# Second attention of a two-layer kernel: stacked query and key halves placed by DMAs through DRAM in place of products with a replication matrix

## The chip, the cores and the metric

One core of one Trainium2 chip runs the whole program. The metric is the device time of one execution in microseconds, and the number for the kernel before is the median of three runs.

## The reference, cut to what matters

The program is four residual steps on x of 8 x 256 x 512: an attention, a mixture of 64 experts, a second attention, a mixture of 8 experts. The change lies in the second attention, which has 32 heads of width 16 and, beside its own keys and values, those of a context:

```python
q = split_heads(h @ Wq); k = split_heads(h @ Wk); v = split_heads(h @ Wv)
q = q * cos + rotate_half(q) * sin
k = k * cos + rotate_half(k) * sin
w = softmax(maximum(q @ k.T * HD ** -0.5 + mask, FMIN))
a_k = split_heads(ctx @ Wk); a_v = split_heads(ctx @ Wv)
a_w = tanh(gate) * softmax(q @ a_k.T * HD ** -0.5)
x = x + tanh(g) * ((w @ v + a_w @ a_v) @ Wo)
```

## The kernel before, in words

`layer1_attention` (line 915) handles the 8 batches in turn. Each batch has a hand-over, in which queries, keys and values are made, and then a loop over 32 units (L1297 on TensorE), each a head pair and one of two blocks of 128 queries: score, maximum, exponential, norm, transpose, value product.

Queries and keys are each split into a high half, rounded to the float32r type, and a low half, the rest. A score is one product over 64 rows per head: four copies of 16 rows, so that high and low of the query meet high and low of the key. The tiles `qs` (128 x 16 x 256) and `ks` (128 x 16 x 512, own keys in the first 256 columns, context keys in the second) hold these stacked copies.

The hand-over of one batch, engine by engine:

- TensorE makes queries (`q_product`, L1250) and keys (L1256, L1338) while the loop before runs out. Then, in `batch` (L1268): the context keys (L1283), the stack of the queries (`stack(0)`, L1285), the values (L1287), the stack of the keys (`stack(1)`, L1289), the context values (L1291), the stack of the context keys (`stack(2)`, L1292). A stack is 16 matmuls of 128 x 512 with the replication matrix `rep` (L1277, L1278) into a ring of four PSUM banks.
- VectorE turns and splits queries and keys (`rotary`, L1126): shuffle, two products with `rope`, sum, high half, low half (L1139, which signals q_split or k_split). ScalarE (L1065) and VectorE (L1161) split the context keys, which frees `score[0]` for the context values (ak_split).
- ScalarE (L1055) and VectorE (L1155) copy the ring's banks into `qs` and `ks` in turn, 24 copies a batch, and ScalarE copies the values (L1058).
- SP's queue holds the loads of the phase (L1004 to L1009), then for each batch the context (L1012, after the context values of the batch before) and the mask (L1015).

The order on each engine is that of the program text, and semaphores tie the engines. The output products of batch b (L1264) run on TensorE in the first units of the loop of batch b + 1. The halves `high` and `low` lie in the memory of `probt`, which the loop writes.

Of the kernel before, what the change touches and what calls it, by code (L numbers as in the profile page):

```python
# [4 lines left out]
F32 = mybir.dt.float32  # L5
# [7 lines left out]
P = 128  # L13
# [901 lines left out]
def layer1_attention(nc, t, d):  # L915
# [11 lines left out]
    OS = NG // 2  # L927
    NR = 3 * NM * 4 // 2
    KT = 2 * ST
    SWAP = [i ^ (HD // 2) for i in range(32)]  # L930
    with ExitStack() as ctx:
# [5 lines left out]
        wo = ph.sb("wo", [P, NG, D])  # L937
        rope = ph.sb("rope", [P, 2, S])
        rep = ph.sb("rep", [P, 2, 2, 4, P], F32R)
        head_gate = ph.sb("head_gate", [P, NH // 2, 4])  # L940
# [14 lines left out]
        for p in range(2):  # L955
# [13 lines left out]
        out = ph.ps("out", [P, D])  # L969
        ring = [tps[:, 0, :], tps[:, 1, :], ot[:, :], out[:, :]]  # L970
        weights_in, ctx_in, mask_in, gates_ready, stats_ready, rstd_ready, xn_ready, xtp_ready, xt_ready = ph.sems(
            "weights_in ctx_in mask_in gates_ready stats_ready rstd_ready xn_ready xtp_ready xt_ready")
        q_done, k_done, ak_done, v_done, av_done, q_turned, k_turned, q_split, k_split, ak_high, ak_split, v_ready = ph.sems(
            "q_done k_done ak_done v_done av_done q_turned k_turned q_split k_split ak_high ak_split v_ready")
        rep_in, rep_ready, stack_done, stacked_act, stacked_dve = ph.sems("rep_in rep_ready stack_done stacked_act stacked_dve")
        score_ready, mask_used, top_ready, exp_ready, norm_ready, prob_ready, tps_ready, probt0_ready, probt1_ready, value_done = ph.sems(
            "score_ready mask_used top_ready exp_ready norm_ready prob_ready tps_ready probt0_ready probt1_ready value_done")
        ot_copied, out_ready, x_added, dve_step, pool_step, norm_seen, dve_seen = ph.sems("ot_copied out_ready x_added dve_step pool_step norm_seen dve_seen")
        block = ctx.enter_context(nc.Block())

        def stack_tiles(c):


            kind, m, a = c // 8, c // 4 % 2 * 2, c % 4
            dst = (qs[:, :, :], ks[:, :, 0:S], ks[:, :, S:2 * S])[kind]
            return kind, m, a, dst[:, 4 * m + a:4 * m + a + 5:4, :]

# [14 lines left out]
        @block.sync  # L1002
        def _(sp):
            for w, n in ((wq, "wq"), (wk, "wk"), (wv, "wv")):  # L1004
                sp.dma_start(w[:, :, :], d[n].rearrange("(c p) n -> p c n", p=P)).then_inc(weights_in, 16)
            sp.dma_start(wo[:, :, :], d["wo"]).then_inc(weights_in, 16)
            sp.dma_start(rope[:, :, :], d["rope"]).then_inc(weights_in, 16)
            sp.dma_start(probt[0][:, 0:2, :, :].rearrange("p a k s -> p (a k s)"), d["rep"]).then_inc(rep_in, 16)
            sp.dma_start(head_gate[:, :, :], d["head_gate"]).then_inc(weights_in, 16)  # L1009

            def load(b):
                sp.dma_start(cxt[:, :, :], d["ctx_t"][ds(b, 1), :, :].rearrange("o (c p) s -> p (o c) s", p=P)).then_inc(ctx_in, 16)  # L1012

            def load_mask(b):
                sp.dma_start(mask[:, :, :], d["mask"][ds(b, 1), :, :].rearrange("o (t p) k -> p (o t) k", p=P)).then_inc(mask_in, 16)  # L1015

            load(0)
            load_mask(0)
            with sp.Fori(1, B) as b:

                sp.wait_ge(av_done, b)
                load(b)
                sp.wait_ge(mask_used, b)
                load_mask(b)

        @block.gpsimd
# [14 lines left out]
        def _(act):  # L1041
# [10 lines left out]
            def batch(b, first=False, last=False):  # L1052
                def stack(c):
                    act.wait_ge(stack_done, NR * b + c + 1)
                    act.activation(stack_tiles(c)[3], ring[c % 4].rearrange("p (t s) -> p t s", s=S), ACT.Copy).then_inc(stacked_act, 1)  # L1055

                def values(k):
                    act.activation(vv[:, k, :, :], score[1 - k // ST][:, k % ST, :].rearrange("p (h d) -> p h d", d=HD), ACT.Copy).then_inc(v_ready, 1)  # L1058

                for c in range(0, 8, 2):  # L1060
                    stack(c)

                act.wait_ge(ak_done, b + 1)
                act.wait_ge(stack_done, NR * b + 8)
                act.activation(high[0][:, :, :], score[0][:, :, :].rearrange("p a (m s) -> p (a m) s", s=S), ACT.Copy).then_inc(ak_high, 1)  # L1065
                act.wait_ge(v_done, b + 1)
                for k in range(ST):
                    values(k)
                for c in range(8, 16, 2):
                    stack(c)  # L1070
                act.wait_ge(av_done, b + 1)
                for k in range(ST, KT):
                    values(k)
                for c in range(16, NR, 2):
                    stack(c)
                for i in range(NU + LT + 2):
# [31 lines left out]
        def _(dve):  # L1108
# [5 lines left out]

            dve.wait_ge(rep_in, 16)
            dve.tensor_copy(rep[:, :, :, :, :].rearrange("p a b c q -> p (a b c q)"), probt[0][:, 0:2, :, :].rearrange("p a k s -> p (a k s)")).then_inc(rep_ready, 1)
            dve.wait_ge(rep_ready, 1)
            dve.wait_ge(rstd_ready, 1)
# [7 lines left out]
            def rotary(b, step):  # L1126

                for n, done, raw_read, split in ((0, q_done, q_turned, q_split), (1, k_done, k_turned, k_split)):
                    dve.wait_ge(done, b + 1)
                    raw = score[n][:, :, :].rearrange("p a (m s) -> p (a m) s", s=S)  # L1130
                    cos = rope[:, 0, :].unsqueeze(1).to_broadcast([P, NM, S])
                    sin = rope[:, 1, :].unsqueeze(1).to_broadcast([P, NM, S])
                    dve.sem_inc(dve_seen, 1)
# [16 lines left out]
            def batch(b, first=False, last=False):  # L1150
                step = Serial(dve, dve_step, ROW_STATS + 1 + 8 + b * steps, steps - 8 if last else steps)

                def stack(c):
                    dve.wait_ge(stack_done, NR * b + c + 1)
                    dve.tensor_copy(stack_tiles(c)[3], ring[c % 4].rearrange("p (t s) -> p t s", s=S)).then_inc(stacked_dve, 1)  # L1155

                for c in range(1, 8, 2):
                    stack(c)

                dve.wait_ge(ak_high, b + 1)  # L1160
                dve.tensor_tensor(low[0][:, :, :], score[0][:, :, :].rearrange("p a (m s) -> p (a m) s", s=S), high[0][:, :, :].bitcast(F32), ALU.subtract).then_inc(ak_split, 1)  # L1161
                for c in range(9, NR, 2):
                    stack(c)

# [63 lines left out]
        def _(pe):  # L1228
            pe.wait_ge(weights_in, 6 * 16)

            def heads_by_position(psum, w, x):
# [36 lines left out]
            def batch(b, first=False, last=False):  # L1268
                def stack(kind):

                    for c in range(8 * kind, 8 * kind + 8):
                        if c >= 4:

                            pe.wait_ge((stacked_act, stacked_dve)[c % 2], NR // 2 * b + c // 2 - 1)
                        _, m, a, _ = stack_tiles(c)
                        n = kind % 2
                        pe.matmul(ring[c % 4], rep[:, min(kind, 1), 0, a, :], high[n][:, m:m + 2, :].rearrange("p m s -> p (m s)"), start=True, stop=False)  # L1277
                        pe.matmul(ring[c % 4], rep[:, min(kind, 1), 1, a, :], low[n][:, m:m + 2, :].rearrange("p m s -> p (m s)"), start=False, stop=True).then_inc(stack_done, 1)  # L1278


                pe.wait_ge(q_turned, b + 1)
                pe.wait_ge(ctx_in, 16 * (b + 1))
                heads_by_position(score[0], wk, cxt).then_inc(ak_done, 1)  # L1283
                pe.wait_ge(q_split, b + 1)
                stack(0)  # L1285
                pe.wait_ge(k_turned, b + 1)
                positions_by_head(score[1], wv, xt).then_inc(v_done, 1)  # L1287
                pe.wait_ge(k_split, b + 1)
                stack(1)  # L1289
                pe.wait_ge(ak_split, b + 1)  # L1290
                positions_by_head(score[0], wv, cxt).then_inc(av_done, 1)  # L1291
                stack(2)  # L1292

                pe.wait_ge(stacked_act, NR // 2 * (b + 1))
                pe.wait_ge(stacked_dve, NR // 2 * (b + 1))
                pe.wait_ge(v_ready, KT * (b + 1))
# [615 lines left out]
def build(nc, d):  # L1912
    d["slots"] = nc.dram_tensor("expert_slots", (SLOTS, D), F32, kind="Internal").ap()
    with ExitStack() as ctx:
        ph = Phase(nc, ctx, "g_")
        t = Shared()
        t.x = ph.sb("x", [P, TT, D])
        t.mv = ph.sb("mv", [P, TT, 2])
        t.vareps = ph.sb("vareps", [P, TT])
        t.rstd = ph.sb("rstd", [P, TT])  # L1920
        t.minus_half = ph.sb("minus_half", [P, TT])
        t.gates = ph.sb("gates", [P, 4])
        t.ident = ph.sb("ident", [P, P])
        t.before = ph.sb("before", [P, P])
        t.ones = ph.sb("ones", [P, P])
        t.mv_at = lambda i, k: t.mv[:, ds(i, 1), k:k + 1].rearrange("p o d -> p (o d)")
        t.rstd_at = lambda i: t.rstd[:, ds(i, 1)]
        load_constants(nc, t, d)
        layer0(nc, t, d)
        layer1_attention(nc, t, d)  # L1930
        moe1(nc, t, d)
# [72 lines left out]
```

## Time and profile before

| what | value |
|---|---|
| median of 3 runs | 3399.29 us (3397.94 to 3399.38) |
| span of the profiled execution | 3395.8 us |
| TensorE busy | 2849.8 us (84%) |
| VectorE, ScalarE, GpSimd busy | 1453.0, 1044.5, 855.5 us |
| mean granted TensorE clock | 0.935 of full speed |
| DMA over the span | 428.78 MB, mean 126 GB/s |

No time of its own is listed for the profiled execution beside its span, and the median of the three runs lies 3.5 us above this span. In the profile the second attention reaches from 1593 to about 2760 us. Times in rows are microseconds from the start of the span; a row of the timeline has the start, the duration, the engine, the line, what was written from what, and in brackets the idle time ahead of it with what ended it.

### The profile page before, as it was taken

To read this page: it belongs to the slowest core of one execution; us is meant where nothing else is said; L and a number is where in the kernel's file an instruction comes from. 1 tells how busy PE (TensorE), PEld (TensorE's weight loads), DVE (VectorE), ACT (ScalarE), POOL (GpSimd) and SP (SyncE) were. 2 spreads that over 40 slices of the span, in tenths; PEclk is the share of its full clock that TensorE was granted. 3 is DMA by queue.
4 is the path that set the end of the run, shared out by engine and by line. 5 is a ranking of instruction groups with operands and counts; after the bars stand their busy time and mean duration, and the time that the engine had idled before them with its cause. 6 is when DMAs were issued, how large, how long until landed. Compare 5 with 4: busy or idle time off the path is not lost. (4 is left out here: it accounts for less than half of the span.)

```text
span 3395.8 us, 49466 instructions
## 1 busy us (share of the span) xinstructions
PE 2849.8 (84%) x13414; PEld 1840.6 (54%) x13415; DVE 1453.0 (43%) x3968; ACT 1044.5 (31%) x3142; POOL 855.5 (25%) x1463
## 2 busy tenths in 40 slices
PE   5799989999999999800889889888898966899992
PEld 2354447777777777500554546545455544455551
DVE  4543111111111111144677685766857653233333
ACT  1120001111111111100467494774947641112220
POOL 0027500000000000175244261542625333000004
PEclk9989989999999999955899999999999985899996
DMA  5493336666666666456000000000000004244445
GB/s 209 175 412 151 146 110 226 227 203 230 213 225 216 206 217 219 151 168 200 9 5 7 11 5 8 5 7 11 2 10 5 1 2 157 102 167 161 151 161 161
DMA packets 143028, 428.78 MB, mean 126 GB/s; under 512 B 16248, under 2 KB 26744, under 8 KB 134528
## 3 DMA queue, kind: packets, MB, share of 16 engines
q1 hardware_dynamic: 88272, 265.39, 22.7%
q0 software_dynamic: 29760, 100.95, 9.3%
q10 hardware_dynamic: 24816, 60.30, 4.5%
q8 instruction: 82, 1.34, 0.2%
q14 instruction: 98, 0.80, 0.1%
HBM read 294.98 MB, written 131.60 MB: 126 GB/s over the span
## 5 line engine op out<-in xcount | busy, mean ns | idle before, releaser
L1038 POOL TENSOR_SCALAR q_prob<-q_prob,q_norm 128x256 f32<-128x256 f32 x1024 | 473.2, 481 | 670.4 <-DVE q_norm L1200 670.4
L300 PE MATMUL q_tps<-g_ident,q_prob 128*128 128x128 f32 x2048 | 275.6, 278 | 109.8 <-POOL q_prob L1038 90.8
L831 PE MATMUL e_po<-e_wd,e_h 128*128 128x512 f32 (+1 forms) x774 | 343.6, 593 | 1.8 <-issue 1.3
L300 PEld LDWEIGHTS q_tps<-g_ident,q_prob 128*128 128x128 f32 x2048 | 221.3, 141 | 181.8 <-POOL q_prob L1038 172.8
L816 PE MATMUL e_pg<-e_xt,e_wg 128*128 128x224 f32 (+6 forms) x1536 | 310.6, 345 | 1.2 <-DMA e_wd<-in_w_down 1.2
L819 PE MATMUL e_pu<-e_xt,e_wu 128*128 128x224 f32 (+6 forms) x1536 | 309.7, 345 | 0.0
L816 PEld LDWEIGHTS e_pg<-e_xt,e_wg 128*128 128x128 f32 (+1 forms) x1536 | 267.4, 181 | 44.4 <-issue 33.0
L731 ACT ACTIVATE e_sg<-e_pg 128x192 f32<-128x192 f32 (+6 forms) x192 | 66.7, 347 | 709.2 <-PE e_pg L816 386.5
L709 POOL DMA_DIRECT2D e_xs<-expert_slots x64 | 45.7, 713 | 924.7 <-PE e_tp L300 848.7
L773 DVE TENSOR_TENSOR e_h<-e_sg,e_pu 128x192 f32<-128x192 f32 (+6 forms) x192 | 72.1, 376 | 471.9 <-PE e_pu L819 364.7
L819 PEld LDWEIGHTS e_pu<-e_xt,e_wu 128*128 128x128 f32 (+1 forms) x1536 | 266.4, 181 | 13.9 <-issue 1.3
L1099 ACT ACTIVATE q_prob<-q_masked,q_ntop 128x256 f32<-128x256 f32 x512 | 256.7, 502 | 43.1 <-DVE q_ntop L1198 41.7
L1099 ACT ACTIVATE q_prob<-q_score,q_ntop 128x256 f32<-128x256 f32 x512 | 232.1, 456 | 0.0
L781 DVE COPY e_eo<-e_po 128x512 f32<-128x512 f32 x129 | 89.2, 691 | 326.9 <-PE e_po L831 326.9
L831 PEld LDWEIGHTS e_po<-e_wd,e_h 128*128 128x128 f32 (+1 forms) x774 | 141.9, 190 | 157.8 <-issue 156.8
L1179 DVE CUSTOM_DVE_ANT_0 q_masked<-q_score,q_mask 128x256 f32<-128x256 f32 x512 | 196.8, 419 | 60.3 <-PE q_score L1304 33.5
L1213 DVE COPY q_probt<-q_tps 128x512 f32<-128x512 f32 x256 | 174.6, 682 | 27.2 <-PE q_tps L300 26.8
L1185 DVE TENSOR_REDUCE q_top<-q_score 128x2 f32<-128x512 f32 x256 | 175.4, 685 | 0.0
L300 PE MATMUL q_score<-g_ident,q_masked 128*128 128x128 f32 x64 | 9.6, 298 | 186.7 <-DVE q_masked L1123 186.7
L1086 ACT ACTIVATE q_probt<-q_tps 128x512 f32<-128x512 f32 x256 | 150.4, 588 | 44.0 <-PE q_tps L300 43.4
L1304 PE MATMUL q_score<-q_ks,q_qs 64*128 64x512 f32 x512 | 129.1, 501 | 25.6 <-ACT q_prob L1099 18.0
L1332 PE MATMUL q_ot<-q_probt,q_vv 128*16 128x256 f32 x2048 | 144.6, 383 | 1.1 <-ACT q_ots L1090 1.1
(256 smaller groups left out, 4295.6 us busy)
## 6 DMA issues: line engine op xcount, KB each, us to landing
e_wg<-in_w_gate SPq DMA_DIRECT2D x64, 704.0 KB, 4.3
e_wu<-in_w_up SPq DMA_DIRECT2D x64, 704.0 KB, 6.5
expert_slots<-z_zero SPq DMA_DIRECT2D x32, 1024.0 KB, 26.4
e_wd<-in_w_down SPq DMA_DIRECT2D x128, 256.0 KB, 7.7
e_xs<-expert_slots POOLq DMA_DIRECT2D x63, 512.0 KB, 4.0
expert_slots<-e_eo ACTq DMA_DIRECT2D x63, 512.0 KB, 8.3
x_wgu<-in_gate_up SPq DMA_DIRECT2D x15, 2048.0 KB, 8.8
expert_slots<-z_zero ACTq DMA_DIRECT2D x16, 1024.0 KB, 5.6
```

What stands on the lines that cost most here:

```text
L300: mm = pe.transpose(psum[:, c * P:(c + 1) * P], src[:, c * P:(c + 1) * P], t.ident[:, :])
L816: mm = pe.matmul(pg[q][0:m, 0:w], wg[p][:, c, f:f + m], xt[p][:, c, 0:w], start=(c == 0), stop=(c == DC - 1))
L819: mm = pe.matmul(pu[q][0:m, 0:w], wu[p][:, c, f:f + m], xt[p][:, c, 0:w], start=(c == 0), stop=(c == DC - 1))
L831: mm = pe.matmul(po[(CT * p + s) % 2][:, :], h[p][0:m, k, s * P:(s + 1) * P], wd[p][0:m, k, :], start=(k == 0), stop=(k == NF - 1))
L1038: pool.tensor_scalar(half, half, norm[u % 2][:, k:k + 1], 1.0, ALU.mult, ALU.mult).then_inc(prob_ready, 1)
L1086: act.activation(probt[g % 2][:, 2 * pr + 1, :, s * P:(s + 1) * P], tps[:, 1, :].rearrange("p (n q) -> p n q", q=P), ACT.Copy).then_inc(pr ...
L1099: act.activation(prob[i % NP][:, k % 2, (k // 2) * S:(k // 2 + 1) * S], src, ACT.Exp, bias=ntop[i % 2][:, k:k + 1], accum_out=total[i % 2] ...
L1179: ins = dve.tensor_tensor_reduce(out=masked[:, i % 2, k, :], in0=score[i % 2][:, k, 0:S], in1=mask[:, s, :], scale=1.0, scalar=FMIN, op0=A ...
L1185: step.later(dve.reduce_max(top[:, 2:4], score[i % 2][:, :, S:2 * S], axis=AX.X))
L1213: dve.tensor_copy(probt[g % 2][:, 2 * pr, :, s * P:(s + 1) * P], tps[:, 0, :].rearrange("p (n q) -> p n q", q=P)).then_inc(probt0_ready, 1)
L1304: mm = pe.matmul(score[i % 2][:, k, :], qs[64 * k:64 * k + 64, pair, s * P:(s + 1) * P], ks[64 * k:64 * k + 64, pair, :], start=True, stop ...
L1332: mm = pe.matmul(ot[32 * c:32 * c + HD, 0:S], vv[:, n, 4 * g + c, :], probt[g % 2][:, c, n, :], start=(n == 0), stop=(n == KT - 1))
```

## The change

The products with `rep` go, and so do the matrix, its load and cast, the ring, and the 24 copies a batch. In their place SP issues DMAs (`put_split`, `get_stack`): for each of queries, keys and context keys it waits for the split, writes the halves to a scratch tensor in DRAM (for queries 2 parts of 512 KB, for keys 3, two DMAs to a part), waits until they have landed, and reads them back into `qs` or `ks` (8 DMAs of 256 KB, each to 32 partitions). Then it turns to the next of the three. TensorE waits for all 24 reads ahead of the loop. ScalarE's split of the context keys, which overwrites the queries' high half, now waits until the queries' writes have landed. The heads' dimensions are laid out anew by reordering the columns of Wq and Wk on the host, with `rope` (twice the size) and the shuffle to match. The scale of the scores moves from `rep` to `rope`. TensorE gets two transposes into `ot` at its start.

The core of the diff:

```diff
-        rope = ph.sb("rope", [P, 2, S])
-        rep = ph.sb("rep", [P, 2, 2, 4, P], F32R)
+        rope = ph.sb("rope", [P, 2, 2, S])
+        def put_split(eng, kind, copies):
+            parts = d["split"][kind]
+            for half in range(2):
+                for at, part in copies:
+                    eng.dma_start(parts[half, at * HD:(at + 1) * HD, :, :, :].rearrange("r a p s -> (r a p s)").rearrange("(q f) -> q f", f=2 * S),
+                                  part[:, 2 * half:2 * half + 2, :].bitcast(F32).rearrange("p m s -> p (m s)")).then_inc(split_out[kind], 16)
+        def get_stack(eng, kind, dst, seconds):
+            parts = d["split"][kind]
+            for half in range(2):
+                for a in range(2):
+                    for k, at in enumerate((0, seconds)):
+                        r = 64 * a + 32 * k
+                        eng.dma_start(dst[r:r + 32, half * PAIRS // 2:(half + 1) * PAIRS // 2, :].bitcast(F32),
+                                      parts[half, at * HD:at * HD + 32, a, :, :]).then_inc(stacked[kind], 16)
...
+            def stack(b, first=False):
+                for kind, dst, split, copies in ((0, qs[:, :, :], q_split, 2), (1, ks[:, :, 0:S], k_split, 3), (2, ks[:, :, S:2 * S], ak_split, 3)):
...
+                    sp.wait_ge(split, b + 1)
+                    put_split(sp, kind, ((0, high[n]), (1, low[n]), (2, high[n]))[:copies])
+                    sp.wait_ge(split_out[kind], 2 * copies * 16 * (b + 1))
+                    get_stack(sp, kind, dst, copies - 2)
...
                 load_mask(b)
+                sp.wait_ge(score_ready, b * NU)
+                sp.sem_inc(sp_seen, 1)
+                stack(b)
...
                 act.wait_ge(ak_done, b + 1)
-                act.wait_ge(stack_done, NR * b + 8)
+                act.wait_ge(split_out[0], 64 * (b + 1))
...
                 heads_by_position(score[0], wk, cxt).then_inc(ak_done, 1)
-                pe.wait_ge(q_split, b + 1)
-                stack(0)
                 pe.wait_ge(k_turned, b + 1)
                 positions_by_head(score[1], wv, xt).then_inc(v_done, 1)
-                pe.wait_ge(k_split, b + 1)
-                stack(1)
                 pe.wait_ge(ak_split, b + 1)
                 positions_by_head(score[0], wv, cxt).then_inc(av_done, 1)
-                stack(2)
-                pe.wait_ge(stacked_act, NR // 2 * (b + 1))
-                pe.wait_ge(stacked_dve, NR // 2 * (b + 1))
+                for kind in range(3):
+                    pe.wait_ge(stacked[kind], 8 * 16 * (b + 1))
```

## Rows read from the trace of the kernel before

**Rows 1.** The page: span, and GB/s of the DMA engines in 40 slices.

```profile
span 3395.8 us, 49466 instructions
...
GB/s 209 175 412 151 146 110 226 227 203 230 213 225 216 206 217 219 151 168 200 9 5 7 11 5 8 5 7 11 2 10 5 1 2 157 102 167 161 151 161 161
```

**Rows 2.** Timeline, hand-over of the first batch: VectorE's query split, then TensorE.

```profile
1633.53 1.23 DVE L1139 TENSOR_TENSOR q_low<-q_probt,q_high 128x1024 fp32r<-128x1024 f32 x1
...
1641.10 0.58 PE L1277 MATMUL q_tps<-q_high,q_rep 128*128 128x512 f32 x1
...
1645.02 7.03 PE L1241 MATMUL q_score<-q_wv,q_prob 128*128 128x512 f32 x16
...
1651.48 0.79 PE L1277 MATMUL q_tps<-q_high,q_rep 128*128 128x512 f32 x1
...
1655.67 7.03 PE L1241 MATMUL q_score<-q_wv,q_cxt 128*128 128x512 f32 x16
...
1662.14 0.80 PE L1277 MATMUL q_tps<-q_high,q_rep 128*128 128x512 f32 x1
...
1667.33 0.73 PE L1304 MATMUL q_score<-q_ks,q_qs 64*128 64x512 f32 x4 [0.83 <-ACT q_ks L1055]
```

**Rows 3.** Timeline, hand-over of the second batch: splits, context keys, value copies, first score.

```profile
1770.77 1.23 DVE L1139 TENSOR_TENSOR q_low<-q_probt,q_high 128x1024 fp32r<-128x1024 f32 x1
...
1773.64 7.07 PE L1235 MATMUL q_score<-q_cxt,q_wk 128*128 128x256 f32 x32
...
1779.69 1.23 DVE L1139 TENSOR_TENSOR q_low<-q_probt,q_high 128x1024 fp32r<-128x1024 f32 x1
...
1802.00 1.09 ACT L1058 ACTIVATE q_vv<-q_score 128x512 f32<-128x512 f32 x2 [6.73 <-PE q_score L1241]
...
1806.72 0.50 PE L1304 MATMUL q_score<-q_ks,q_qs 64*128 64x512 f32 x2 [0.96 <-DVE q_ks L1155]
1807.15 1.98 PE L1264 MATMUL q_out<-q_wo,q_ots 128*128 128x512 f32 x4
```

**Rows 4.** DMA issues: count, KB of one, median us from issue to landing.

```profile
w_up_to<-in_up_to SPq DMA_DIRECT2D x1, 32.0 KB, 1.9
...
out<-g_x SPq DMA_DIRECT2D x16, 256.0 KB, 3.7
...
q_mask<-in_mask SPq DMA_DIRECT2D x8, 256.0 KB, 2.7
```

**Rows 5.** Windows where the DMA engines are full: us, engines' busy, clock, DMA share, GB/s.

```profile
190.00:250.00 60.00, 59.03 (x227) 32.71 (x227) 28.59 (x95) 15.10 (x30) 12.35 (x19) 1.00 1.01 426
...
1595.50:1603.00 7.50, 0.00 (x0) 0.00 (x0) 7.46 (x17) 0.00 (x0) 0.00 (x0) 0.50 1.00 383
1611.50:1613.50 2.00, 0.00 (x0) 0.00 (x0) 0.36 (x2) 0.23 (x1) 0.00 (x0) 0.50 1.08 345
...
172.00:173.00 1.00, 0.00 (x0) 0.00 (x0) 0.00 (x0) 0.00 (x0) 1.00 (x1) 0.50 1.03 311
```

**Rows 6.** The loads around 172 us: SP's issues on the timeline, and landings.

```profile
161.47 3.21 SPq L389 DMA_DIRECT2D r_wd<-in_sh_down  x6
...
r_wd<-in_sh_down SPq DMA_DIRECT2D x2, 192.0 KB, 10.5
```

**Rows 7.** Windows of the first loop's start: us, TensorE first; clock is third last.

```profile
1670.00:1671.00 1.00, 0.00 (x0) 0.00 (x0) 1.00 (x5) 1.00 (x6) 0.00 (x0) 1.00 0.00 0
1671.00:1672.00 1.00, 0.32 (x2) 0.29 (x2) 0.46 (x4) 0.63 (x4) 0.00 (x0) 0.50 0.00 0
...
1680.00:1681.00 1.00, 0.85 (x4) 0.44 (x3) 0.82 (x2) 1.00 (x4) 0.91 (x3) 0.50 0.00 0
1681.00:1682.00 1.00, 0.96 (x8) 0.72 (x6) 1.00 (x5) 1.00 (x5) 0.93 (x3) 0.88 0.00 0
```

**Rows 8.** Timeline, start of the phase: the end of the loads, and the matrix's cast.

```profile
1612.80 0.23 ACT L1043 ACTIVATE q_head_gate<-q_head_gate 128x32 f32<-128x32 f32 x1 [191.53 <-DMA q_head_gate<-in_head_gate]
...
1613.22 1.23 DVE L1116 CAST q_rep<-q_probt 128x2048 fp32r<-128x2048 f32 x1
```

## The prediction made before the run

> **What bounds the kernel now.** I read the page first, for the place of the phase: the span is 3395.8 us, and from the 20th to the 32nd of its 40 slices the DMA engines move 11 GB/s or less [rows 1]. That is the second attention; its engines work there with almost no transfers beside them. The reader should see an idle resource, which is what the change draws on.
>
> The timeline comes next, for what a batch waits for between its splits and its first score. Call S the end of VectorE's split of the queries. In the first batch S is 1633.53 + 1.23 = 1634.8 and the first score starts at 1667.3, so S + 32.6 [rows 2]. In the second it is 1772.0 and 1806.7, so S + 34.7 [rows 3]; the other six are like it. TensorE is occupied all this time. The three stacks take 1641.1 to 1645.0, 1651.5 to 1655.7 and 1662.1 to 1667.3: 3.9, 4.2 and 5.2 us, the last with the drain of its copies [rows 2].
>
> Then the DMA issues and the windows with full engines, for the price of a transfer: 1.9 us from issue to landing for one with next to no bytes [rows 4], 426 GB/s when writing DRAM, 383 when loading rows of 2 KB and 345 when loading rows of 1 KB or less [rows 5]. The windows around the first loop's start show what TensorE's clock does after quiet [rows 7].
>
> **Part by part.** *Removed, on TensorE.* Without stacks, TensorE ends the context keys at 1773.6 + 7.1 = 1780.7 [rows 3], then makes two value products of 7.03 us [rows 2], and ScalarE copies the last values in 1.1 us [rows 3]. That is 1795.9, S + 23.9. If the transfers cost nothing, each batch would gain 34.7 - 23.9 = 10.8 us. The copies on ScalarE and VectorE go too, but they lay beside the stacks and are in the 10.8.
>
> *Added, on SP's queue.* SP does one thing after the other: write queries (4 DMAs of 256 KB, 1.05 MB), wait, read queries (8, 2.1 MB), write keys (6, 1.57 MB), wait, read (2.1 MB), then the same for the context keys. That is 38 DMAs and 10.5 MB a batch. Issue costs about 3.21 / 6 = 0.54 us each [rows 6]; eight reads are issued in 4.3 us while the engines need longer for them, so it hides behind the transfers. Each turn from write to read costs a trip of about 2.0 us, taken from the 1.9 of the smallest transfer; a 256 KB write alone lands in 3.7 [rows 4], which is 0.6 for its bytes and more than 2 for the trip, so 2.0 is the low side. Writes go at 0.41 MB/us, between 383 and 426: 2.6 us for the queries, 3.8 for each set of keys. The keys' writes stand behind the queries' reads in the queue, and the key split at 1780.9 is S + 8.9 [rows 3], so the wait for it costs nothing. With G for reading one stack the chain from S is
>
> 2.0 + 2.6 (write) + 2.0 + G + 3.8 (read, next write) + 2.0 + G + 3.8 + 2.0 + G = 18.2 + 3G.
>
> *The price of G is not in the trace.* Each read fills 32 partitions, and every large load of the trace names 96 or 128. **Bounds:** at best a 32-partition read runs like a full one, 2.1 MB in 5.5 us for the queries at 383 GB/s, and 6.1 for keys at 345, whose pieces in `ks` are 1 KB long [rows 5]. At worst the rate goes with the partitions named, a quarter of 400, and G is 21; 256 KB read alone take 2.7 us [rows 4], and eight in turn would take 21.6, the same end. One row leans away from the best: the two loads of 96 partitions issued last before 164.7 land 10.5 us after their issue [rows 6], and in 172 to 173, ahead of that, the engines are full (1.03) yet move 311 GB/s [rows 5]. Three quarters of 400 is 300. That says partitions count, and cannot tell a step from a proportion. I take half the best rate, 213 GB/s, the middle of a factor of four: G = 9.8, chain 47.7.
>
> The Trainium skill, page "SBUF — State Buffer", section "Door 1: The DMA port swizzle (why `[64,N]` ≈ `[32,N]`)", says that the first 32 partitions reach 8 of 16 ports, about 218 GB/s. It speaks against this change: by it, as an estimate, G would be 9.6 and the sum 5 us lower than mine. No run here shows it yet for 32 partitions; by that rule, the 311 at 96 partitions is no surprise.
>
> *Per batch.* 47.7 - 34.7 = 13.0 for seven batches and 47.7 - 32.6 = 15.1 for the first: **106 us**.
>
> *What is late next: TensorE's clock.* TensorE would stand idle from S + 23 to S + 47. In the first loop it is quiet once its first scores end at 1668.1 [rows 2]; its granted clock is 1.00 up to 1671, then 0.50 (1.2 GHz of 2.4), and back only in 1681 to 1682, ten us on [rows 7]. So each loop would start at 1.2 GHz. From the second batch on, the loop begins with output products, 1.98 us a unit right behind a 0.50 us score [rows 3]: TensorE binds there. I take 8 of those ten us, as it has more to do there than in the first loop, and at half clock they put it back by 4. Bounds: nothing, if other engines bind after all, and 8 us a batch if the low clock lasts twice as long. Four times seven: **28 us**. The first loop is cold already.
>
> *Edits with small cost.* The loads lose `rep`, 1.05 MB, and gain 0.26 MB of `rope`: 0.79 MB at 383 is 2.0 us. The tanh on `head_gate` starts at 1612.8 when the loads end, and the cast of 1.23 us stands behind it ahead of the first normalise [rows 8]. Together **-3.3 us**, once. The two transposes at TensorE's start lie in the wait for the first normalised rows. ScalarE's new wait ends at S + 2.0 + 2.6 + 2.0 at the latest, before the context keys are done at S + 8.7, so nothing queues behind it. The context and mask loads come behind the reads on SP's queue, and have a whole loop to land.
>
> **Sum:** 106 + 28 - 3.3 = +131 on the profiled 3395.8, so 3527; the median lies 3.5 above that execution, so **3530 us**.
>
> **Rivals.** *Full rate.* A 32-partition read runs as a full one. The Trainium skill, "DMA: Bandwidth & Descriptors", "Why a DMA increments its semaphore by 16 and not by 1", has 32 rows spread over 16 engines, which would suit it; the traces so far show only 128 rows so fast. Against it stands the 311 of 96 rows. The chain is 18.2 + 5.5 + 2 x 6.1 = 35.9, which is 1.2 x 7 + 3.3 = 12 over now; with the clock's 28 and the -3.3 it gives +36, 3436, and 3408 if the cold clock costs nothing. Chance 0.22.
>
> *A quarter.* G = 21, chain 81.2: 46.5 x 7 + 48.6 = 374, with the clock and the loads +399, 3798. For it: the lone 2.7 us. Against: reads queue behind one another and need not be paid singly. Chance 0.05.
>
> *Faster.* The transfers all run at the fill's 426: 2.5 + 2 x 3.7 + 8 + 3 x 4.9 = 32.6, a gain of 2.1 x 7, nothing in the first, -15; and TensorE's clock stays up through the gap, so with -3.3 it gives -18, 3381. It decides where a loop starts: only if the chain with what the clock takes stays under S + 34.7. Against it: the gap would be 9 us, and in the first loop a shorter quiet, after 1668, already brought the clock down. Chance 0.04.
>
> **The numbers.** The forecast has 0.67, and 0.02 stays for what I don't see. Its own range: G from 9 to 12.2 (1 KB pieces at half of 345) and the clock from 0 to 8 gives chains of 45 to 55 and sums of +83 to +216, some 3482 to 3615. The range for 8 in 10 reaches down into the full rate's case, and leaves out its lowest end, the faster case, the quarter and the top of the forecast: 3412 to 3590. A measurement of this kernel can tell about 0.2%, 6.8 us. Faster by more than that has the last rival's 0.04; within it lies the full rate with a clock that costs next to nothing, 0.05; slower has 0.91.
>
> **What would show it.** In the profile after, lines L1277, L1278 and the copies behind them are gone, and TensorE's wait ahead of the first score of each batch ends on a DMA into `q_ks`. First score at S + 47 with the engines full and near 213 GB/s while reads run: right. S + 36 with 345 to 383: the full rate. S + 80: the quarter. The clock should stand at 0.50 at the start of each loop for about 8 us, and units there should be longer than before. The forecast is wrong if TensorE starts its loops before S + 35, or if reads and writes overlap more than one queue's order allows.

## The result, and the profile after

The kernel after takes 3572.44 us, the median of 4 runs (3568.18 to 3575.66), beside 3398.61 us for the kernel before on the same chip: a ratio of 1.0511, 95% interval 1.0496 to 1.0525. It is slower. The span of its profiled execution is 3566.5 us, 170.7 above the 3395.8 of before.

The page of the kernel after, in answer to [rows 1]: span, granted clock and GB/s in 40 slices.

```profile
span 3566.5 us, 48685 instructions
...
PEclk9999999999999999557989899898989875999996
...
GB/s 202 199 367 168 106 166 226 222 216 216 216 225 207 216 219 178 153 170 162 5 124 48 81 96 31 127 4 124 17 111 65 57 2 183 116 120 180 144 114 154
```

The quiet slices of the second attention now carry traffic, and in every other slice or so of them the clock falls below 0.9. The reader should then go to one batch. The timeline of the kernel after, in answer to [rows 2, 3]: VectorE's query split of the first batch and its first score, then the second batch on VectorE, TensorE and SP.

```profile
1632.04 1.23 DVE L1150 TENSOR_TENSOR q_low<-q_probt,q_high 128x1024 fp32r<-128x1024 f32 x1
...
1683.14 1.22 PE L1290 MATMUL q_score<-q_ks,q_qs 64*128 64x512 f32 x4 [29.46 <-DMA q_ks<-split]
...
1786.44 1.23 DVE L1150 TENSOR_TENSOR q_low<-q_probt,q_high 128x1024 fp32r<-128x1024 f32 x1
...
1803.09 7.03 PE L1245 MATMUL q_score<-q_wv,q_cxt 128*128 128x512 f32 x16
1835.99 0.80 PE L1290 MATMUL q_score<-q_ks,q_qs 64*128 64x512 f32 x2 [25.87 <-DMA q_ks<-split]
1836.71 3.54 PE L1268 MATMUL q_out<-q_wo,q_ots 128*128 128x512 f32 x4
...
1787.70 0.34 SPq L985 DMA_DIRECT2D split<-q_high  x1
...
1791.84 3.58 SPq L995 DMA_DIRECT2D q_qs<-split  x8
...
1807.06 3.78 SPq L995 DMA_DIRECT2D q_ks<-split  x8
...
1823.16 3.77 SPq L995 DMA_DIRECT2D q_ks<-split  x8
```

S is 1633.27 in the first batch and its first score S + 49.9; in the second S is 1787.67 and the score S + 48.3. TensorE has nothing to do from 1810.1 on, and the wait that ends its 25.87 us is a read into `q_ks`. The three rows of SP's reads cut the chain into its links. Last, output products take 3.54 us a unit where they took 1.98 [rows 3].

Windows of the kernel after, second batch (columns as in [rows 5]): reads, writes, reads, then the clock before and after the loop's start.

```profile
1809.00:1817.00 8.00, 1.12 (x3) 0.19 (x1) 0.00 (x0) 1.09 (x2) 0.00 (x0) 0.72 1.14 208
1819.00:1822.00 3.00, 0.00 (x0) 0.00 (x0) 0.00 (x0) 0.00 (x0) 0.00 (x0) 0.50 1.05 404
1825.00:1835.00 10.00, 0.00 (x0) 0.00 (x0) 0.00 (x0) 0.00 (x0) 0.00 (x0) 0.50 1.14 206
...
1811.00:1812.00 1.00, 0.00 (x0) 0.00 (x0) 0.00 (x0) 0.24 (x1) 0.00 (x0) 1.00 1.14 218
1812.00:1813.00 1.00, 0.00 (x0) 0.00 (x0) 0.00 (x0) 0.00 (x0) 0.00 (x0) 0.78 1.15 190
...
1838.00:1839.00 1.00, 1.00 (x2) 0.40 (x2) 0.52 (x2) 0.41 (x1) 0.00 (x0) 0.50 0.00 0
1839.00:1840.00 1.00, 1.00 (x2) 0.00 (x0) 0.00 (x0) 1.00 (x6) 0.00 (x0) 0.56 0.00 0
1840.00:1841.00 1.00, 1.00 (x4) 0.48 (x4) 0.09 (x1) 0.59 (x4) 0.00 (x0) 1.00 0.00 0
```

Reads hold the DMA engines at a share over 1 and move 206 to 208 GB/s; writes move 404. The granted clock falls to 0.50 some 2.4 us after TensorE stops and stays there until 1839 to 1840. That is some 3.9 us after this loop's start; in the seven loops from the second batch on it comes back 3.3 to 6 us after the start.

Laying the two timelines side by side, batch by batch, puts the 170.7 us of the spans in these places:

| where | us |
|---|---|
| phase starts 1.77 later (first load at 1594.86 after 1593.09), first S 1.49 earlier | -1.5 |
| S to first score, eight batches: sum 394.9 in place of 279.3 | +115.6 |
| first to last score, eight loops: 83.1 to 84.3 in place of 81.5 (82.4 in the last), the first 79.0 for 79.2 | +15.0 |
| last score to next S | +0.1 |
| last score of the attention to the end: 694.0 in place of 652.5 | **+41.5** |

The last line lies in code that the change does not touch. The groups by line of VectorE find it. Kernel before, then the kernel after (idle time ahead of the group, and what ended it, stand at the end):

```profile
L1760 DVE TENSOR_SCALAR x_gate<-x_pg,x_bgu 128x384 f32<-128x384 f32 (+2 forms) x60 | 32.7, 546 | 104.5 <-PE x_pg L1825 98.5 <-issue 6.0
```

```profile
L1746 DVE TENSOR_SCALAR x_gate<-x_pg,x_bgu 128x384 f32<-128x384 f32 (+2 forms) x60 | 32.8, 546 | 152.4 <-PE x_pg L1811 97.8 <-issue 54.5
```

In the last mixture VectorE waits 54.5 us in place of 6.0 for nothing that the profile shows as a releaser (`issue`). Below, this is called the late VectorE. The timeline of the kernel after has these waits at five places, each ahead of the first instruction of an expert's job. Four of them, of 11.65 to 12.55 us, begin right after SP has issued the next expert's weights; the last, of 6.32 us, has no weights ahead of it. One issue of weights and three of the waits:

```profile
3166.27 0.34 SPq L1648 DMA_DIRECT2D x_wgu<-in_gate_up  x1
...
3178.67 0.62 DVE L1746 TENSOR_SCALAR x_gate<-x_pg,x_bgu 128x384 f32<-128x384 f32 x1 [11.83 <-issue]
...
3300.36 0.48 DVE L1746 TENSOR_SCALAR x_gate<-x_pg,x_bgu 128x256 f32<-128x256 f32 x1 [12.17 <-issue]
...
3488.72 0.35 DVE L1746 TENSOR_SCALAR x_gate<-x_pg,x_bgu 128x128 f32<-128x128 f32 x1 [6.32 <-issue]
```

### The profile page after: what moved, and what is told of

Same layout as the page of the kernel before. It is cut to its first block and busy times, and to the rows that moved or that the text cites. A ratio compares the mean times of both kernels' runs of the same rounds, so it can differ in the third digit from the quotient of the medians.

```text
span 3566.5 us, 48685 instructions
## 1 busy us (share of the span) xinstructions
PE 2787.2 (78%) x13032; PEld 1784.3 (50%) x13033; DVE 1385.7 (39%) x3871; ACT 992.3 (28%) x3046; POOL 857.1 (24%) x1463
## 3 DMA queue, kind: packets, MB, share of 16 engines
q1 hardware_dynamic: 144448, 348.51, 31.5%
q14 instruction: 132, 1.08, 0.1%
## 5 line engine op out<-in xcount | busy, mean ns | idle before, releaser
L709 POOL DMA_DIRECT2D e_xs<-expert_slots x64 | 45.7, 713 | 925.3 <-PE e_tp L300 849.4
L1290 PEld LDWEIGHTS q_score<-q_ks,q_qs 64*128 64x128 f32 x512 | 49.3, 189 | 335.4 <-issue 243.5
L1811 PE MATMUL x_pg<-x_xt,x_wgu 128*128 128x384 f32 (+2 forms) x480 | 146.4, 452 | 32.1 <-DVE x_up L1753 31.3
```

The costliest lines, as they stand in the source:

```text
L1290: mm = pe.matmul(score[i % 2][:, k, :], qs[64 * k:64 * k + 64, pair, s * P:(s + 1) * P], ks[64 * k:64 * k + 64, pair, :], start=True, stop ...
L1811: mm = pe.matmul(psum[k % 2][:, 0:m * P], wgu[p][:, c, half, k * P:(k + 1) * P], xt[p][:, c, 0:m * P], start=(c == 0), stop=(c == DC - 1))
```

## The experiments

Four questions: what makes VectorE late in the last mixture, what the low clock costs, why reads run at 206 GB/s, and whether part of the change is worth having.

### VectorE's code, 16 places on (e1_pad16)

```diff
+            for _ in range(16):
+                dve.sem_inc(dve_seen, 1)
             dve.wait_ge(gates_ready, 1)
```

> The changed kernel with 16 instructions without effect put into VectorE's program at the start of the second attention, where VectorE waits for a load. Theory of code: the 41 us that the changed kernel loses behind the attention (694.0 us from the last score to the end of the span, where the kernel before takes 652.5) come from five waits of VectorE in the last mixture that end on nothing the profile shows, 54.5 us together, and they depend on where VectorE's code lies; then moving the code by 16 instructions changes these waits by 10 us or more, and the attention stays as it is (first score of a batch 49 us after its query split). Rival, the scratch tensor in DRAM or other traffic slows that phase: the stretch stays within 5 us of 694 and the waits stay.

Measured: 3528.58 us (3526.3 to 3534.8), ratio 1.0383 (1.0365 to 1.0400); first scores at S + 48.1 to 50.4, and 650.8 us behind the last score. The groups by line have:

```profile
L1748 DVE TENSOR_SCALAR x_gate<-x_pg,x_bgu 128x384 f32<-128x384 f32 (+2 forms) x60 | 32.8, 546 | 104.5 <-PE x_pg L1813 98.5 <-issue 6.0
```

Sixteen instructions that do nothing, ahead of the attention, give back 43.9 us, in waits that lie 1560 to 1880 us behind them. The attention itself is unchanged.

### The same on ScalarE (e5_act_pad)

```diff
+            for _ in range(16):
+                act.sem_inc(act_seen, 1)
             prologue(0)
```

> Control to the first run: the changed kernel with the 16 instructions without effect in ScalarE's program in place of VectorE's. Theory of VectorE's code: its position stays, so the last mixture keeps its five late jobs, VectorE's waits on nothing there stay near 54 us and the span near 3566. Rival, any change to the program's layout, on whatever engine, undoes the waits: they fall under 10 us and the span comes near 3528.

Measured: 3575.89 us, one run; 64.0 us of the late VectorE. So a shift in time or in another engine's code is not what helps.

### The kernel before with VectorE's code moved (e6_before_14, e11_before_78)

The edit is that of the first experiment, in the kernel before, with 14 and with 78 instructions.

> The kernel before, with 14 instructions without effect in VectorE's program at the start of the second attention. VectorE's program has 2882 instructions in the kernel before, 2832 in the changed one, 2848 in the first run here and 2866 in the fourth; only 2832 has the waits. If the position counts in steps that divide 64, 2896 = 2832 + 64 has them too: VectorE's waits on nothing in the last mixture come to some 50 us and the time to 3440, with the attention untouched. If the waits belong to the change (its transfers or its scratch tensor), or the steps don't divide 64, the kernel stays at 3400 with 6 us of such waits.

Measured: 3399.72 us, one run, 5.9 us idle. The guess about steps that divide 64 falls.

> The kernel before with 78 no-effect instructions on VectorE ahead of its wait for the gates of the second attention: VectorE's program becomes 2960 instructions, 128 more than the 2832 of the kernel after. If places repeat every 128 instructions, VectorE's idle time at x_gate with no releaser is 55 to 65 us and the time about 3445 to 3455. If they do not, it stays at 6 us and 3400.

Measured: 3446.42 us, one run, beside 3399.81. Groups by line:

```profile
L1762 DVE TENSOR_SCALAR x_gate<-x_pg,x_bgu 128x384 f32<-128x384 f32 (+2 forms) x60 | 32.8, 546 | 153.3 <-PE x_pg L1827 90.0 <-issue 63.4
```

The kernel before, whose attention runs as ever (first scores at S + 32.6, 34.7, 35.6), becomes 46.6 us slower by instructions that do nothing. The two known bad lengths of VectorE's program are 2832 and 2960 instructions, 128 apart; 2848, 2866, 2882 and 2896 are good. The DMA page of each kernel has a queue of kind instruction that goes with it. Before, after, the first experiment and this last one (packets, MB):

```profile
q14 instruction: 98, 0.80, 0.1%
```

```profile
q14 instruction: 132, 1.08, 0.1%
```

```profile
q14 instruction: 97, 0.79, 0.1%
```

```profile
q14 instruction: 133, 1.09, 0.1%
```

All kernels without the late VectorE have 97 or 98 packets, all with it 132 or 133: some 35 more, of 1.08 MB / 132 = 8.2 KB. They lie in the last mixture. The same queue in the last 406 us of the kernel after, from 3160 on, and of the first experiment:

```profile
q14 instruction: 37, 0.30, 0.3%
```

```profile
q14 instruction: 3, 0.02, 0.0%
```

In the kernel after three of them lie between 3166 and 3179, where VectorE waits 11.83 us and SP's 3 MB of weights fill the engines. The reading that fits is that the loop over experts, with a branch at each job, loads code again in one position of the program and not in another, and the load stands behind the weights where there are any. The Trainium skill, "Runtime: NRT & Kernel Launch", section "Instruction fetch mechanics", has a taken branch to a target outside the loaded window force a DMA before execution goes on, which fits; it also calls the cost of crossing a block mostly hidden and gives a block as 16 KiB, where this queue's packets are 8.2 KB and one such wait lasted up to 12.55 us. Shown is that the place of VectorE's code decides; that the packets are VectorE's code is argued from time and count, as the profile does not name their engine. A count alone says little: the other instruction queue, q8, has 35 packets in the first experiment and 82 in e9 below, and VectorE's idle time is 6.0 us in both.

### TensorE kept busy (e7_clock_kept, e9_clock_27)

Both carry the 16 instructions of the first experiment, and matmuls whose result nothing reads, 54 or 27 a batch:

```diff
+                for _ in range(54):
+                    pe.matmul(tps[:, 0, :], wq[:, 0, 0:P], wv[:, 0, :], start=True, stop=True)
                 for kind in range(3):
                     pe.wait_ge(stacked[kind], 8 * 16 * (b + 1))
```

> The first run here (16 instructions in VectorE's program) with 54 matmuls of 128 x 512 added to TensorE behind the context values of each batch, written to a bank that nobody reads before it is written anew: they fill the wait for the transfers up to about S + 47. Theory of the clock: the loops from the second batch on are 2.2 us longer than before (83.7 to 84.7 in place of 81.5) because they start at 1.2 GHz; kept busy, TensorE starts them at 2.4 GHz, they come back to 81.5 to 82, and the kernel gains 7 x 2.2 = 15 us on 3528.6, so 3513. Rival, the loops are longer for another reason (the context load behind the reads, the tiles written by DMA): they stay at 84 and the time at 3528.

Measured: 3667.87 us, ratio 1.0789. The matmuls took some 46 us a batch, about 0.86 each and twice what was expected, so they put the first scores back to S + 67 to 69. The loops from the second batch on, though, took 81.8 to 81.9 us. They start at a granted clock of 1.00 and keep it.

> The kernel after with the 16 no-effect instructions on VectorE and, ahead of TensorE's wait for the stacks, 27 matmuls of 128x512 f32 per batch whose result nothing reads. At the 0.86 us each that the 54 took, they last some 23 us and end at about S + 46, ahead of the DMAs' S + 48 to 50. Theory (the loops start slowly because TensorE stood idle): first score at S + 48 to 50 as with the no-effect instructions alone, loops 81.9 in place of 83.4 to 84.7, so 7 x 2.2 = 15 us less than 3528.6, about 3513. Rival (the short idle time that remains is enough to bring the clock down, or the slow start has another cause): loops 83 to 84 and 3528.

Measured: 3534.11 us (3528.59 to 3535.57), ratio 1.0390 (1.0373 to 1.0408); loops 83.5 to 85.1. The rival holds. Timeline and windows of the second batch of this kernel:

```profile
1808.38 23.34 PE L1283 MATMUL q_tps<-q_wv,q_wq 128*128 128x512 f32 x54
1834.85 0.80 PE L1294 MATMUL q_score<-q_ks,q_qs 64*128 64x512 f32 x2 [3.12 <-DMA q_ks<-split]
```

```profile
1832.00:1834.00 2.00, 0.00 (x0) 0.00 (x0) 0.00 (x0) 0.00 (x0) 0.00 (x0) 1.00 1.15 193
...
1836.00:1840.00 4.00, 4.00 (x6) 1.03 (x5) 1.38 (x6) 1.99 (x8) 0.00 (x0) 0.50 0.00 0
1840.00:1841.00 1.00, 1.00 (x3) 0.50 (x2) 0.70 (x5) 0.00 (x0) 0.00 (x0) 0.50 0.06 16
1841.00:1842.00 1.00, 1.00 (x4) 0.45 (x2) 0.97 (x6) 0.00 (x0) 0.00 (x0) 0.92 0.00 0
```

Here 3.12 us without work cost the loop as much as 25.87 did: the clock is still 1.00 while TensorE stands, and goes to 0.50 (1.2 GHz) as it starts again. In e7, where no read ends TensorE's wait, the clock stays. The length of a gap alone does not decide, as e8 below shows.

### Reads on two queues (e2_two_queues, e10_two_queues_pad)

SP reads partitions 0 to 63, ScalarE's queue 64 to 127, at once; e10 adds the 16 instructions.

```diff
-                for a in range(2):
-                    for k, at in enumerate((0, seconds)):
+                for k, at in enumerate((0, seconds)):
...
-                    get_stack(sp, kind, dst, copies - 2)
+                    get_stack(sp, kind, dst, copies - 2, 0)
...
+                act.wait_ge(split_out[1], 96 * (b + 1))
+                get_stack(act, 1, ks[:, :, 0:S], 1, 1)
                 act.wait_ge(v_done, b + 1)
```

> The changed kernel with the reads of partitions 0 to 63 issued by SP and those of 64 to 127 by ScalarE, same transfers, same bytes. Theory of partitions: a read of 32 neighbouring partitions is held to some 200 GB/s because these partitions share half of the way into SBUF; with one read to each half in flight at once the engines move 350 to 400 GB/s, reading a stack takes 5.5 to 6 us in place of 10.3, and the first score comes at S + 36 to 38 in place of S + 49. Rival, reads serialize whatever their partitions: 200 to 215 GB/s and S + 48 to 50 as before.

Measured: 3534.27 us, ratio 1.0399 (1.0382 to 1.0416); first scores at S + 43.9 to 45.6, between the two theories; 65.0 us of the late VectorE. A window in the key reads, ahead of the next writes:

```profile
1803.00:1806.00 3.00, 0.21 (x1) 0.00 (x0) 0.00 (x0) 1.09 (x2) 0.00 (x0) 0.94 1.07 242
```

242 GB/s against 208 is 16% more. The Trainium skill, "SBUF — State Buffer", section "Can I just issue two DMAs to hit both halves?", answers no and gives 6%; here the gain is larger, and still far from double.

> The kernel with the reads on two queues and the 16 no-effect instructions on VectorE together. Theory (the two effects are independent: the hand-over's 4 to 5 us a batch lie in the second attention, VectorE's late instructions in the last mixture): first score at S + 44 to 46, VectorE's idle time at x_gate with no releaser 6 us in place of 65, so between 3475 (the two queues' 3534 less 59) and 3495 (the 3528.6 of the no-effect instructions less 8 x 4.2). Rival (the stalls belong to the two queues' own traffic, not to the place of VectorE's code): 60 us or more stay, 3534.

Measured: 3487.61 us (3486.57 to 3491.92), ratio 1.0262 (1.0245 to 1.0279), 6.0 us idle, first scores at S + 43.9 to 45.7: the two effects add.

### Reads across 128 partitions (e3_wide_reads)

```diff
+            rows = parts.rearrange("h r a p s -> (h r a) p s")
+            for j in range(8):
+                eng.dma_start(dst[:, 2 * j:2 * j + 2, :].bitcast(F32), rows[0:128, 2 * (j % 4):2 * (j % 4) + 2, :]).then_inc(stacked[kind], 16)
```

> The changed kernel with each of the eight reads of a stack sent to all 128 partitions and a quarter of the columns, in place of 32 partitions and half the columns; as many DMAs, as many bytes. It leaves out the right placement, so the scores and what follows from them are not the reference's, and only the time up to the first scores is read. Theory of partitions: 345 to 400 GB/s while reads run and the first score at S + 36 to 39. Rival, reading back what was just written to DRAM, or pieces of 1 KB, holds the rate: 200 to 215 GB/s and S + 48 to 50.

Measured: 3526.39 us, one run, first scores at S + 42.5 to 45.0, 55.3 us of the late VectorE. A window in its last read of the first batch:

```profile
1671.00:1676.00 5.00, 0.00 (x0) 0.00 (x0) 0.00 (x0) 0.00 (x0) 0.00 (x0) 0.50 0.91 281
```

The same bytes in as many DMAs, on four times the partitions, move at 281 GB/s in this window where they moved at 206, and not at the 345 to 383 of [rows 5]. The links of the second batch, from one stack's reads to the next and to the first score, take 13.6, 15.1 and 10.4 us where they took 15.2, 16.1 and 12.8. So the count of partitions is a likely cause of the slow reads, and not the only one; the edit also cuts the run read from a row of the scratch from 8 KB to 2 KB and takes other rows for the keys, and these are not shown apart from the partitions. What takes the rest (the scratch in DRAM just written, its row order, the size of a piece) was not tried.

### Part of the change (e4_queries_only, e8_keys_too)

e4 places only the queries through DRAM; keys and context keys keep their products with `rep`. e8 places queries and own keys, on two queues, and keeps the products for the context keys. From e4:

```diff
                 for kind, dst, split, copies in ((0, qs[:, :, :], q_split, 2), ...
+                    if kind in (1, 2):
+                        continue
...
+                pe.wait_ge(k_split, b + 1)
+                stack(1)
                 pe.wait_ge(ak_split, b + 1)
                 positions_by_head(score[0], wv, cxt).then_inc(av_done, 1)
+                stack(2)
```

> Only the queries' stack goes through DRAM; keys and context keys are stacked by products with a replication matrix as in the kernel before. Theory: the price of the change is a chain of transfers longer than the products it replaces, and one stack's chain ends by S + 18, under TensorE's own work; TensorE then loses only the 3.9 us of one stack, the first score comes at S + 31 in place of 35.3 (before) and 49.3 (changed), the clock stays at 1.00 at the loops' start, and the attention is some 30 us shorter than in the kernel before: about 3367 us, plus up to 45 if VectorE's code lies badly in the last mixture. Rival, moving any stack off TensorE slows the hand-over: first score at S + 35 or later.

Measured: **3371.13 us** (3368.52 to 3372.88), ratio 0.9919 (0.9903 to 0.9936): 0.8% below the kernel before and 5.6% below the kernel after. First scores at S + 28.9 and then 30.9 to 31.5. Timeline of its second batch, S = 1769.89:

```profile
1774.02 4.76 SPq L1003 DMA_DIRECT2D q_qs<-split  x8
...
1801.00 0.49 PE L1335 MATMUL q_score<-q_ks,q_qs 64*128 64x512 f32 x2 [1.06 <-DVE q_ks L1192]
1801.42 1.98 PE L1298 MATMUL q_out<-q_wo,q_ots 128*128 128x512 f32 x4
```

The query reads begin at S + 4.1 and have 27 us to land; the first score waits on the last copy into `ks`, as before, and the loop starts at full clock (1.98 us a unit). The stack that left TensorE is worth 3.6 to 4.5 us a batch.

> Queries and own keys go through DRAM, read back on two queues as in the second run here; only the context keys are stacked by products. TensorE's own work would end at S + 26.7 (35.3 less two stacks of 3.9 and 4.2), and the second read of the two-queue run was over at about S + 28. Theory of the chain: two stacks just fit, first score at S + 27 to 29, 2 to 4 us a batch earlier than with the queries alone (31.2), so 3338 to 3356 with VectorE's code in a good place. Rival, transfers that finish so late bring a wait of their own: first score at S + 31 or later, no gain over 3371.

Measured: 3374.61 us (3364.0 to 3378.39), ratio 0.9929 (0.9913 to 0.9946): no more gain than e4. The first scores come at S + 29.6 to 32.0, nearer the rival's S + 31 than the theory's S + 27 to 29. TensorE's scores wait 19.6 us on reads into `q_ks` over the eight batches, and the second and third loops, at a clock of 0.50 near their start, take 84.4 and 83.3 us; the own keys' trip through DRAM takes back what their stack gave. The loops from the fourth on keep 1.00 and take 81.7 to 81.8 us (82.3 the last), though four of these five too begin as the reads land. Ahead of the last of them TensorE stands for 3.52 us:

```profile
2629.38 0.50 PE L1333 MATMUL q_score<-q_ks,q_qs 64*128 64x512 f32 x2 [3.52 <-DMA q_ks<-split]
2629.80 1.98 PE L1298 MATMUL q_out<-q_wo,q_ots 128*128 128x512 f32 x4
```

So a gap longer than the 3.12 us of e9 left the clock alone. What decides between them is not shown.

## Why the prediction came out as it did

**The sign and the size.** 3530 was forecast, 3572 measured, inside the range. The forecast's mechanism accounts for the attention: +131 forecast, and the parts above but the last give 170.7 - 41.5 = 129.2. That the two agree so closely is luck in part: the chain came out 9.6 us above its forecast and the clock 13 below. With VectorE's code 16 places on, where the last mixture runs as before, the kernel takes 3528.6.

**The chain.** Its links in the second batch, forecast and measured: S to the query reads 4.6 and 4.2; to the key reads 15.6 and 15.2; to the context reads 15.6 and 16.1; to the first score 11.8 and 12.8. In all 47.7 and 48.3, in the others up to 49.9; over eight batches +106 and +115.6. The rate of a read was 213 forecast and 206 measured; as the 213 was a choice in the middle of a factor of four, this hit is partly luck too. The Trainium skill's 218 GB/s for 32 partitions, "SBUF — State Buffer", "Door 1: The DMA port swizzle (why `[64,N]` ≈ `[32,N]`)", agrees within 6%, but the reads of e3, on all 128 partitions, stay at 281, so something else holds them. The prediction named one cause where there seem to be at least two. The rivals at the full rate, a quarter, and faster fall with the windows.

**The clock.** It does fall, and units are longer, as forecast. The loops that keep the clock, in e7 and from the fourth batch of e8 on, take 81.7 to 81.9 us beside the 81.5 of before, so the clock is nearly all of it; most of those of e8 begin as the reads land, so the transfers themselves cost a loop little. Its size was off: four us a batch forecast, 2.2 measured, 28 and 15 in all, because the clock came back after 3.3 to 6 us of the loop and not 8.

**The small terms.** First S, less the later start of the phase, is 3.3 us earlier, as forecast. The 1.77 us ahead of the phase were not followed. The ends of the tanh answer to [rows 8]:

```profile
1612.92 0.23 ACT L1068 ACTIVATE q_head_gate<-q_head_gate 128x32 f32<-128x32 f32 x1 [191.44 <-DMA q_head_gate<-in_head_gate]
```

and 1.77 us of later start stand against 0.12 of later tanh. The first normalise, at 1613.34, no longer has a cast ahead of it. ScalarE's new wait cost nothing: it goes on at 1796.51, S + 8.8, when the context keys are done.

**The step that failed** is the sum itself, "106 + 28 - 3.3 on the profiled 3395.8". It lets all behind the attention keep its time. The change takes instructions out of VectorE's program, so all of its later code moves, and the loop of the last mixture came to a place where it costs 41.5 us. The kernel before with its VectorE code moved by 78 instructions pays 46.6 for the same. The sum has no term for what the removal does to code elsewhere, and gives no reason for putting it at nothing.

## What to carry to other kernels

A price that no row shows is bounded by its nearest rows, and a trip through DRAM pays when other work covers the whole of it: here one stack of three was free, and three in a row were a chain of 48 us. When a change moves time in code that it doesn't touch, look for idle time with no releaser, see in which stretch the packets of the instruction queues fall, and move that engine's code by a few instructions that do nothing before blaming the change.

## What the runs showed of the hardware

- The time of a loop with branches depended on where its code lies: 6 us of idle time in four lengths of VectorE's program, 54.5 to 65.0 in two lengths 128 apart, with 35 packets more. Which other places are bad is open. VectorE also idles ahead of the context's low half in five batches of the kernel after, 37.6 us in all; there the context's writes stand behind the key reads in SP's queue, at S + 24.6 when the split is done at S + 17.5, so it costs nothing.
- A 3.12 us gap on TensorE (e9) was followed by about 6 us of work at the lower of the two clocks, a gap of 25.87 (the kernel after) by about 4, and one of 3.52 (e8) by none.
- A 128x512 f32 matmul takes two records of 0.43 us at full clock.
- Reading scratch back: 206 GB/s on 32 partitions, 242 with two queues on both halves, 281 on 128, each in one window; writing it, 404.
